# Ternary down tiles stored from GpSimd's queue, weight sums one step later, first chunk rounded amid the weight units

### What does this kernel compute?

```python
x = L0_attn_x                                   # (8, 4096, 1024) float32
x = _layernorm(x + attn(x, W_q, W_k, W_v, W_o)) # 16 heads of 64, a scan over time:
    # G += k (k' C); S += k k'; C += q v'; o = q' (S C - G); then out @ W_o
x = _layernorm(x + ffn(x, w_gate, w_up, w_down))
    # bitlinear: weights rounded to -1, 0, 1 by mean(|w|) of the whole matrix,
    # rows of x rounded to 8 bits by max(|x|);
    # ffn = bitlinear(silu(bitlinear(x, w_gate)) * bitlinear(x, w_up), w_down)
```

### Which lines change?

The 48 sums lie in steps 1 to 13 instead of 0 to 13. The stores of units 64 to 95 leave SyncE's program: GpSimd, which waits for unit u - 4 anyhow before it loads unit u into the same buffer, issues the store of unit u - 4 just ahead of that load; one more call in step 30 stores the last unit. VectorE rounds the first chunk (x_round(0)) in step 29 after the second unit of the step, which is unit 85, instead of after all of them.

```diff
 def sums_at(i):
-    lo, hi = (min(max(k, 0), 14) * 48 // 14 for k in (i, i + 1))
+    lo, hi = (min(max(k - 1, 0), 13) * 48 // 13 for k in (i, i + 1))
     return range(lo, hi)
...
-            def w8_stores(i):
-                for u in quants_at(i):
-                    if u >= 64:
-                        ws, wn = unit_done(u)
-                        e.wait_ge(ws, wn)
-                        eng.dma_start(out=w8_hbm[:, (u - 64) * D:(u - 63) * D],
-                                      in_=p0w8[u % 2][:]).then_inc(d_w8[u % 2], 16)
...
                                   ).then_inc(d_s1[(i - 1) % 3], 16)
-                w8_stores(i)
                 if i + 2 < NC:
                     x_load(i + 2)
...
             def unit_load(u):
+                if u >= NP0:
+                    done = u - NP0
+                    ws, wn = unit_done(done)
+                    e.wait_ge(ws, wn)
+                    if done >= 64:
+                        eng.dma_start(out=w8_hbm[:, (done - 64) * D:(done - 63) * D],
+                                      in_=p0w8[done % 2][:]).then_inc(d_w8[done % 2], 16)
                 if u >= 96:
                     return
                 wi, b, ss = unit_of(u)
-                if u >= NP0:
-                    ws, wn = unit_done(u - NP0)
-                    e.wait_ge(ws, wn)
...
                 pump(i)
+                if i == NC - 2:
+                    unit_load(99)
...
                 for u in quants_at(i):
                     if not on_act(u):
                         unit_q(u)
+                    if i == NC - 3 and u == quants_at(i)[1]:
+                        x_round(0)
...
                 pump(i)
-                if i == NC - 3:
-                    x_round(0)
```

### Where does the old version spend its time?

The page is one execution under the profiler, slowest core; times in us unless marked ns, Lnnn a source line. Parts: engine busy times, 40 slices in busy tenths (PEclk is TensorE's granted clock), DMA queues, the critical chain, the costliest instruction groups (busy, mean ns, idle before and its releaser), DMA issues.

```text
span 2084.4 us, 39569 instructions; the slowest of 8 cores (2059.5 to 2084.4 us)
## 1 busy us (share of the span) xinstructions
PE 1970.3 (95%) x15330; PEld 1077.2 (52%) x15330; DVE 1084.4 (52%) x1604; ACT 815.2 (39%) x1037; POOL 155.9 (7%) x300
## 2 busy tenths in 40 slices
PE   3699999999998789999999999999999999999998
PEld 3477777677766434444444444444444444444443
DVE  0266565777866555444544454445444544454443
ACT  1366666676765433232223222322232223222221
POOL 2011121222211100000000000000000000000000
PEclk9899999999998899999999999999999999999999
DMA  9987996778776534223222222221232123212311
GB/s 132 253 226 238 269 260 179 202 199 224 206 206 206 170 118 110 50 56 68 56 51 59 64 56 51 64 67 48 51 71 62 46 51 76 56 46 51 76 36 51
DMA packets 240791, 237.61 MB, mean 114 GB/s; under 512 B 174432, under 2 KB 203232, under 8 KB 236000
## 3 DMA queue, kind: packets, MB, share of 16 engines
q0 software_dynamic: 47744, 117.45, 22.9%
q1 hardware_dynamic: 192864, 117.64, 21.5%
HBM read 172.13 MB, written 37.75 MB: 101 GB/s over the span
## 4 chain that ended last, share of the span: by engine, by line
PE 86%; DMA 6%; DVE 3%; issue 2%; ACT 2%; another core or an unknown queue 1%; POOL 0%; DVEq 0%; POOLq 0%; SPq 0%; ACTq 0%
PE pd L630 21%; PE pg L618 21%; PE pu L618 21%; PE pb L477 9%; PE pb L490 4%; PE pb L591 3%; DMA wk_sb<-wk 2%; PE pb L524 1%; DMA w_hbm<-p0w 1%; PE pb L618 1%; DMA xTb<-xT 1%; PE pb L567 1%; DMA p0in<-wg 1%; DVE p0w L712 1%
## 5 line engine op out<-in xcount | busy, mean ns | idle before, releaser
L992 ACT ACTIVATE ht<-pg,cons,xsc 128x512 f32<-128x512 f32 x252 | 195.7, 777 | 791.2 <-PE pg L618 791.2
L618 PE MATMUL pg<-wgs,xqT 128*128 128x512 fp8e4 x2016 | 476.2, 379 | 3.3 <-ACT ht L992 1.7
L618 PE MATMUL pu<-wus,xqT 128*128 128x512 fp8e4 x2016 | 476.2, 379 | 0.0
L795 DVE SCALAR_TENSOR_TENSOR ht<-pu,xsc,ht 128x512 f32<-128x512 f32 x252 | 189.1, 751 | 546.5 <-PE pu L618 546.1
L630 PE MATMUL pd<-wds,hqT 128*128 128x512 fp8e4 x2048 | 447.1, 379 | 0.0
L630 PEld LDWEIGHTS pd<-wds,hqT 128*128 128x128 bf16 x2048 | 200.4, 98 | 241.6
L618 PEld LDWEIGHTS pg<-wgs,xqT 128*128 128x128 bf16 x2016 | 197.1, 98 | 241.7 <-issue 4.6
L618 PEld LDWEIGHTS pu<-wus,xqT 128*128 128x128 bf16 x2016 | 197.2, 98 | 237.9
L999 ACT ACTIVATE ht<-ht,cons,hsc 128x1024 f32<-128x1024 f32 x128 | 148.4, 1230 | 130.2 <-DVE hsc L814 130.2
L477 PE MATMUL pb<-xTb,wq_sb 128*128 128x128 bf16 x2048 | 131.1, 229 | 49.2 <-DMA wq_sb<-wq 25.9
L800 DVE TENSOR_REDUCE amp<-ht 128x1 f32<-128x1024 f32 x128 | 156.1, 1220 | 13.7 <-DVE ht L795 0.9
(11 more groups left out here) (103 smaller groups left out, 1595.0 us busy)
## 6 DMA issues: line engine op xcount, KB each, us to landing
x_c<-x SPq DMA_DIRECT2D x32, 512.0 KB, 7.2
s_hbm<-x_c SPq DMA_DIRECT2D x32, 512.0 KB, 6.4
p0in<-wg POOLq DMA_DIRECT2D x32, 512.0 KB, 7.3
p0in<-wu POOLq DMA_DIRECT2D x32, 512.0 KB, 6.4
p0in<-wd POOLq DMA_DIRECT2D x32, 512.0 KB, 5.3
s1x<-s_hbm SPq DMA_DIRECT2D x32, 512.0 KB, 3.3
y<-r2t SPq DMA_DIRECT2D x32, 512.0 KB, 3.0
wgs<-wg POOLq DMA_DIRECT2D x12, 1024.0 KB, 15.4
```

The source lines that it names most:

```text
L618: mm = eng.matmul(ps[:], xqT[c % 2][:, ic * 128:(ic + 1) * 128], ws[:, co:co + 512], start=(ic == 0), stop=(ic == 7))
L795: eng.scalar_tensor_tensor(hsl, up[:], xsc[:, 2 * (c % 4) + 1:2 * (c % 4) + 2], hsl, ALU.mult, ALU.mult).then_inc(v_h, 1)
L992: eng.activation(ht[c % 2][:, p * 512:(p + 1) * 512], gate[:], AF.Silu, bias=CZERO, scale=xsc[:, 2 * (c % 4):2 * (c % 4) + 1]).then_inc(s_ ...
```

### What were the times without the change?

| | before |
|---|---|
| time, median of 3 runs | 2077.67 us (2076.2 to 2080.52) |
| profiled execution, slowest core's span | 2084.4 us (cores 2059.5 to 2084.4) |
| TensorE (PE) busy | 1970.3 us, 95% |
| VectorE (DVE) busy | 1084.4 us, 52% |
| ScalarE (ACT) busy | 815.2 us, 39% |
| GpSimd (POOL) busy | 155.9 us, 7% |
| DMA, mean over the span | 114 GB/s |

### Faster or slower?

Change in run time: -0.23%.

| | before | after |
|---|---|---|
| time, median of 20 runs | 2078.08 us | 2073.82 us |
| ratio of after to before, 95% interval | | 0.9977 (0.9969 to 0.9986) |
| slowest core of the profiled execution | 2084.4 us | 2072.2 us |

The ratio makes the change 0.23% faster, or 4.8 us of 2078; 16 us were forecast.

What follows compares the result with a forecast made beforehand. TensorE, busy 95% of the span, was taken as the bound, with only attention able to give time back. 12.7 + 6.1 - 2 = 17 us, less 1, took 2077.7 to 2062 us; 8 in 10 between 2054 and 2073.

Steps and rivals of the forecast that it cites:

- the start: Attention step 0: without sums TensorE loses its 10.2 us stall and v_proj runs 2.5 us shorter, 12.7 us gained.
- the handover: Attention into feed-forward: first chunk xqT rounded and transposed some ten us earlier, so TensorE's 6.1 us wait goes.
- the move of the stores: Attention part: GpSimd's queue frees them from the s1 store but adds issue and p0in loads; even, 2 us either way.
- the denser loads: Sum steps after step 0: the same 48 MB in 13 steps, about 7% more per step, 2 us given back.
- The strongest way to the other side: VectorE's 8 store waits: GpSimd's stores land some 4 us later behind 512 KB loads, 32 us; 2091 us, slower 0.05.

### Why was the prediction wrong?

The forecast was 2062 us, a gain of 16, with 2073 us as the top of the range; measured were 2073.82 us, and by the ratio a gain of 4.8. It had the direction and the terms of the start and the handover, and took the move of the stores as even; the main cause of the small gain is that this move cost some 8 us, most of it because the load of x moved with it. Below, the mean span is the mean over the 8 cores and the executions of a kernel, 2070.0 us before and 2062.6 for the changed kernel, and the lengths of stages are means of the 8 cores in one profiled execution each.

- **The start: right.** The prediction gave 12.7 us for leaving step 0 without sums and 2 us back for the denser loads after it. The traces of the kernels before and after are 12.5 and 2.2 us apart there. With the sums alone put back into 14 steps step 0 took 10.7 us more, steps 2 to 13 took 1.1 us less, and the mean span rose by 10.2 us, from 2062.6 to 2072.8. The sum of the two terms is borne out; that the 2 us given back came so close is partly luck, as other profiles with the same sums differ by 2.6 us in these steps.
- **The handover: right in size, wrong in its reason's weight.** For the first transposed chunk of the feed-forward part, for which TensorE waited, it gave 6.1 us; 5.8 came, between the output projection of step 29 and that of step 30. The prediction named both the early rounding of the chunk and SyncE's queue. With the rounding alone put back behind all weight units of step 29 this stretch was 23.4 us, against 22.5 in the changed kernel and 28.3 before. With the stores back on SyncE's queue, but the transpose issued ahead of the last of them, it was 22.8. So it is the transpose's place in SyncE's queue that paid: it leaves 0.8 us after the rounding, where it took 7.4 us before behind stores and a load of x.
- **The stores: the step that failed.** The prediction took the move of the 32 down-tile stores from SyncE's queue to GpSimd's "as even, 2 us either way". The main cause of the small gain is this move: with the stores put back on SyncE's queue, and the load of x with that behind them again, the mean span fell from 2062.6 to 2054.8 us, and the ratio to the kernel before from 0.9977 to 0.9932. That is 14 us faster than before, close to the 16 forecast without any cost of the stores. The 7.8 us have three parts, two of which no term stood for; by the stages they are 3.4, 2.4 and 2.6 us, 8.4 together, where the two profiled executions are 8.2 us apart in mean span.
  - *The load of x moved too.* Taken off SyncE's queue, the stores no longer hold back the load of the next x, so its 512 KB start amid the first stores of the step. With the stores left on GpSimd and only that load held back, steps 26 to 29 took 101.2 instead of 104.6 us, the mean span was 2057.9, 4.7 us less, and the ratio 0.9933, as good as with the stores on SyncE. So this is the largest part, and in the slowest core's time no other shows clear of the noise. The prediction counted what leaves the stores' queue, not what comes in beside it. That the early load costs by slowing a store which VectorE waits for is shown for one wait only, told below; the median landing of the stores is no shorter with the load held back (3.5 against 3.2 us).
  - *GpSimd's issue.* It was named in the prediction, without a price. With x loaded late and the stores on GpSimd, steps 26 to 29 took 101.2 us, 1.5 more than in the kernel before and 2.4 more than with the stores on SyncE; each is one execution. The landing itself is hardly longer: median 3.2 us for both kernels in these steps, mean of the cores, with a least of 1.7 us from SyncE and 2.0 from GpSimd on the cores profiled. What grows is the time until the issue. GpSimd spends 0.55 us on each store, and the last store of a step waits behind its square root of the next step: those of steps 25 to 27 landed 8.4 to 9.2 us after their unit was done, against 3.8 to 3.9 before. ScalarE's first unit of that next step needs the same buffer, so ScalarE waits: 15 us for stores in steps 26 to 29, with x loaded early or late, against 10 with SyncE's queue. The Trainium skill, "DMA: Bandwidth & Descriptors", section "Latency and other measured facts", gives about 0.6 us to the first byte for SyncE's path and about 1 us for GpSimd's; the 0.3 us between the least landings agree in direction.
  - *The end of the program.* GpSimd's last drain grew from 5.34 to 7.96 us in every core, and as it ends the program, 2.6 us of it count. From the first matmul with the down weights to the end both kernels differ by just that, 1280.0 and 1282.6 us. The prediction looked at the feed-forward part only as a chain of TensorE without gaps and didn't look at what ends the last microseconds.
- **The strongest way to the other side** was told as stores that land 4 us later behind loads of 512 KB, at each of VectorE's 8 waits. Something near it exists: in step 27 on one core VectorE waited 4.88 us when the load of x left 0.14 us after the store, and 1.81 us with x loaded late. But there the load was that of x, from the other queue, and not one of the weights ahead in the same one; and they don't come at each wait: the median landing is that of before. The Trainium skill, "DMA: Bandwidth & Descriptors", section "Queues, rings and completion order", says that a DMA engine takes turns between the queues that have work, packet by packet; by that a store on a queue of its own still shares the engines with the load, and the 4.88 against 1.81 us agree.

What adds up: 12.5 at the start and 5.8 at the handover gained, less 2.2 in steps 2 to 13, 4.9 in steps 26 to 29 and 2.6 at the end, is 8.6 us, and the two profiled executions are 8.5 us apart in their mean spans; over more executions the distance is 7.4 us. The time that is reported is the slowest core's, and there only 4.8 us arrive. Of the difference 1.7 us stand in the slowest core's distance from the mean, 11.2 us in the changed kernel against 9.5 before; why, and whether it is more than chance, no run settles. The rest goes with the executions of the kernel before, which are others in the two comparisons: those behind the 2070.0 took 2079.5 us at the median, those behind the ratio 2077.8.

### What carries over to other kernels?

A DMA that is moved off a queue was also holding back what stood behind it there: before moving it, list what then starts earlier and which short transfer it will run beside. Put large loads that have slack behind the small stores that an engine waits for, even by a wait that no data needs: here that wait alone was worth 4.7 us of mean span. Before a store goes to another engine's queue, look at what that engine does between two stores: here a square root that waits for another engine made the last store of each step some 5 us later. And look at what ends the last microseconds of a program; here all 2.6 us of a longer tail counted.

### What did the runs show of the hardware that was not expected?

- GpSimd's drain at the end of the program took 5.34 us after 168 DMAs of GpSimd, in the kernel before and with the stores on SyncE; 7.96 us after 200, with the 32 tile stores, wherever x was loaded; and 8.45 us after 231, with 31 more stores of the same shape. It is the same on all 8 cores, to 0.01 us. The steps are 2.62 us for 32 DMAs and 0.49 for 31, so it isn't proportional to their number, and what sets it stays open.
- A 512 KB load on the same queue, ahead of stores that an engine waits for and itself waiting for another store, cost 22.9 us in mean span against that load behind the stores; the same early load on a queue apart from the stores cost 4.7.
